# Routing raw rows, splitting the expert weights piecewise between attention units, and batching the routing 5, 5, 3, 3

### What is the reference?

```python
x = x + attention(_ln_c(x), ...)            # 4 heads of 32, softmax over the last axis, bias and gate
t = x.reshape(B, -1, D)                     # 8192 tokens, D = 128
xf = _ln_t(t)                               # (t - mean) / sqrt(var + 1e-5)
gate_logits = xf @ Wg + bg
top_w, top_i = top_k(gate_logits, 2); top_w = softmax(top_w)
for e in range(8):
    h = gelu(xf @ W1[e] + b1[e])            # 128 -> 512
    out = out + w_dense[:, e:e + 1] * (h @ W2[e] + b2[e])
t = t + out
```

### What was edited?

- `pay` holds the rows themselves: attention's residual is added in place in it (`xt` is now a view of `pay`), and the scatters carry raw rows with their `rstd` and `shift` in two more columns. The rows are normalised after they are loaded for a tile: half by VectorE (`normalise_first`, three tiles ahead), half by GpSimd (`normalise_second`, five tiles ahead, in place of one of the two clears in `pause`; the other is made smaller). ScalarE's `normalise_rows` is gone.
- The weights have memory of their own during attention. VectorE squares them in 8 pieces of 1,024 columns (steps 3 to 6), the scales follow in step 8, GpSimd writes the high halves in 16 pieces of 512 columns from step 9 on, and VectorE the low halves from step 10 on, three a step. ScalarE's `square_weights` and `high_weights` are gone.
- The batches are 5, 5, 3, 3 groups, up to 6 scatters a step in place of 5, one step earlier after a batch is ready.
- The last batch's statistics and scales are computed in the step before its logits are taken. GpSimd's wait for `totals_summed` before scatters is gone. A Gelu is called once on ScalarE behind the last gate exponential.

```diff
-    PHASES = ((0, 3), (3, 7), (7, 10), (10, 13), (13, 16))
+    PHASES = ((0, 5), (5, 10), (10, 13), (13, 16))
-        xt = sb("xt", [P, HALF, W])
+        pay = sb("pay", [P, HALF, ROW])
+        xt, rstd_row, shift_row = pay[:, :, 0:W], pay[:, :, W + 2], pay[:, :, W + 3]
-        PER_STEP = 5
+        PER_STEP = 6
...
-                            if step_no > PHASE_READY[k] + 5)
-                done = min(known, done + PER_STEP) if step_no <= LAST + 1 else known
+                            if step_no >= PHASE_READY[k] + 5)
+                done = min(known, done + PER_STEP) if step_no <= LAST else known
...
-                        if s == LAST + 2 and n == first:
-                            pool.wait_ge(totals_summed, len(PHASES))
...
+            def high_weight(j):
+                pool.wait_ge(hscale_ready, 1)
+                n = j // WP
+                nc.gpsimd.tensor_scalar(weight_piece(w_h, j), raw_piece(j), hscale[:, n:n + 1], None, ALU.mult).then_inc(w_high, 1)
...
+            def normalise_second(t):
+                pool.wait_ge(rows_loaded[t % IN_BUFS], 16 * (t // IN_BUFS + 1))
+                half = rows_in[t % IN_BUFS][:, 1]
+                nc.gpsimd.tensor_scalar(half[:, 0:W], half[:, 0:W], half[:, W + 2:W + 3], half[:, W + 3:W + 4],
+                                        ALU.mult, ALU.add).then_inc(rows_second, 1)
             def pause(t):
-                nc.gpsimd.memset(placed[:], 0.0)
-                nc.gpsimd.memset(ranked[:], 0.0).then_inc(paused, 1)
+                if t + AHEAD < TILES:
+                    normalise_second(t + AHEAD)
+                else:
+                    nc.gpsimd.memset(ranked[:, 0:P], 0.0)
+                nc.gpsimd.memset(placed[:, 0:P], 0.0).then_inc(paused, 1)
+                wait(pool, rows_second, min(t + AHEAD + 1, TILES))
...
-            def normalise_rows(g, first, stop):
-            def square_weights():
-            def high_weights():
...
+                if k == len(PHASES) - 1:
+                    nc.scalar.activation(gelu_start[:], identity[:, 0:1], ACT.Gelu)
...
+            def square_weight(j):
+                dve.wait_ge(ffn_in, 32)
+                chain.link(nc.vector.tensor_tensor_reduce(
+                    w_junk, raw_piece(j, 2 * NQ), raw_piece(j, 2 * NQ), scale=1.0, scalar=0.0, op0=ALU.mult, op1=ALU.add,
+                    accum_out=wsq_part[:, j // (WP // 2), j % (WP // 2):j % (WP // 2) + 1]))
+            def low_weight(j):
+                dve.wait_ge(w_high, j + 1)
+                n = j // WP
+                nc.vector.scalar_tensor_tensor(weight_piece(w_l, j), raw_piece(j), hscale[:, n:n + 1], weight_piece(w_h, j),
+                                               ALU.mult, ALU.subtract).then_inc(w_split, 1)
+            def weight_work(s, spot):
+                if SQUARES <= s < SQUARES + WP // 2 and spot < 2:
+                    square_weight(2 * (s - SQUARES) + spot)
+                if s == WSCALES - 1 and spot == 2:
+                    sum_weights()
+                for j in weight_pieces(s, WSCALES + 2)[spot:spot + 1]:
+                    low_weight(j)
...
+                if closing:
+                    group_statistics(fresh, 0, R)
+                    phase_variances(whole)
+                    phase_scales(whole, range(3))
...
+            def normalise_first(t):
+                dve.wait_ge(rows_loaded[t % IN_BUFS], 16 * (t // IN_BUFS + 1))
+                half = rows_in[t % IN_BUFS][:, 0]
+                nc.vector.tensor_scalar(half[:, 0:W], half[:, 0:W], half[:, W + 2:W + 3], half[:, W + 3:W + 4],
+                                        ALU.mult, ALU.add).then_inc(rows_first, 1)
...
-                    pe.wait_ge(rows_loaded[b], 16 * (t // IN_BUFS + 1))
+                    pe.wait_ge(rows_first, t + 1)
+                    pe.wait_ge(rows_second, t + 1)
```

More of the change, by code:

```diff
@@ L96, in build @@
     IN_BUFS = 8
+    AHEAD = 5
     YO_BUFS = 4
     GROUPS = HALF // R
-    PHASES = ((0, 3), (3, 7), (7, 10), (10, 13), (13, 16))
+    PHASES = ((0, 5), (5, 10), (10, 13), (13, 16))
     MOST = R * max(stop - first for first, stop in PHASES)
@@ L103, in build @@
     B2_ROWS = 65
-    WPIECE = E * HID // UNITS
+    WP = E * HID // NQ
+    SQUARES, WSCALES, WPIECES = 3, 8, 3
     assert W == P and H == P and 2 * C == P and HC == P and UNITS % 2 == 0
@@ L115, in sem @@
             return ctx.enter_context(nc.semaphore(name))
-        xt = sb("xt", [P, HALF, W])
+        pay = sb("pay", [P, HALF, ROW])
+        pay_i = pay[:].bitcast(I32)
+        xt, rstd_row, shift_row = pay[:, :, 0:W], pay[:, :, W + 2], pay[:, :, W + 3]
         shared = sb("shared", [P, HALF, W])
@@ L144, in build @@
         wg_sb = sb("wg_sb", [P, E])
-        wsq = sb("wsq", [P, 2])
+        wsq_part = sb("wsq_part", [P, 2, WP // 2])
+        wsq = sb("wsq", [P, 4])
         hscale = sb("hscale", [P, 4])
@@ L166, in build @@
         gate_e = sb("gate_e", [P, MOST])
+        gelu_start = sb("gelu_start", [P, 1])
         posf = sb("posf", [P, 2, MOST])
@@ L183, in build @@
         b1_sq = sb("b1_sq", [P, E * HB])
-        b1_sum = sb("b1_sum", [P, 1])
         bgate_all = sb("bgate_all", [P, E])
@@ L194, in build @@
         preamble_memory.close()
-        pay = sb("pay", [P, HALF, ROW])
-        pay_i = pay[:].bitcast(I32)
+        w_all = sb("w_all", [P, 4, E, HB, P], F16)
+        w_h, w_l = ([w_all[:, k + n] for n in range(2)] for k in (0, 2))
+        w_junk = w_all[:, 2].rearrange("p e b d -> p (e b d)").bitcast(F32)[:, 0:2 * NQ]
         attention_memory = ExitStack()
@@ L237, in sbm @@
             return ctx.enter_context(nc.sbuf_tensor(name, shape, dt))
-        w_h = [sbm(f"w{n}_h", [P, E, HB, P], F16) for n in (1, 2)]
-        w_l = [sbm(f"w{n}_l", [P, E, HB, P], F16) for n in (1, 2)]
+        other_half = sbm("other_half", [P, HALF, W])
         b2_row = sbm("b2_row", [B2_ROWS, E * P])
@@ L289, in build @@
         bias_in = sem("bias_in")
-        bias_ready = sem("bias_ready")
         wrep_transposed = sem("wrep_transposed")
@@ L321, in build @@
         wsq_ready = sem("wsq_ready")
-        b1_summing = sem("b1_summing")
-        b1_summed = sem("b1_summed")
+        wsq_taken = sem("wsq_taken")
         dve_step2 = sem("dve_step2")
@@ L332, in build @@
         scales_ready = sem("scales_ready")
-        xn_ready = sem("xn_ready")
+        rows_first = sem("rows_first")
+        rows_second = sem("rows_second")
         xn_turned = sem("xn_turned")
@@ L390, in group_after @@
             return u // 2 if u % 2 == 1 and 0 < u < UNITS else None
[L392 to L397, removed]
         def phase_rows(k):
@@ L423, in scatter_at, with weight_pieces, weight_piece, raw_piece @@
                 n -= 2 * rows_in_phase
+        def weight_pieces(s, first):
+            done = WPIECES * (s - first)
+            return range(max(0, min(done, 2 * WP)), max(0, min(done + WPIECES, 2 * WP)))
+        def weight_piece(w, j):
+            n, k = divmod(j, WP)
+            return w[n].rearrange("p e b d -> p (e b d)")[:, k * NQ:(k + 1) * NQ]
+        def raw_piece(j, size=NQ):
+            n, k = divmod(j, E * HID // size)
+            return w_raw[n].rearrange("p a r w -> p (a r w)")[:, k * size:(k + 1) * size]
         def attention_steps(step):
@@ L566, in _ @@
                 for f in range(2):
-                    for back, out_v in ((shared, outputs_v[0]), (pay, outputs_v[1])):
-                        sp.dma_start(back[f * C:(f + 1) * C, k, 0:W], out_v[f, :, k, :]).then_inc(y_in[c], 16)
+                    for back, out_v in ((shared, outputs_v[0]), (other_half, outputs_v[1])):
+                        sp.dma_start(back[f * C:(f + 1) * C, k, :], out_v[f, :, k, :]).then_inc(y_in[c], 16)
             for c in range(TC):
@@ L638, in scatter_rows @@
                 slot, i, opens = scatter_at(n)
-                if slot == 0 and i % R == 0:
-                    pool.wait_ge(xn_ready, i // R + 1)
                 if opens:
@@ L683, in step @@
                 scatter(range(first + 4, stop))
+                for j in weight_pieces(s, WSCALES + 1):
+                    high_weight(j)
+                    pool.wait_ge(w_high, j + 1)
             pool.wait_ge(x1_ready, CH)
             attention_steps(step)
-            def pause(t):
-                nc.gpsimd.memset(placed[:], 0.0)
-                nc.gpsimd.memset(ranked[:], 0.0).then_inc(paused, 1)
+            def normalise_second(t):
[3 more added lines that the diff above has]
+                                        ALU.mult, ALU.add).then_inc(rows_second, 1)
+            def pause(t):
+                if t + AHEAD < TILES:
[4 more added lines that the diff above has]
+                wait(pool, rows_second, min(t + AHEAD + 1, TILES))
                 pool.wait_ge(paused, t + 1)
@@ L703, in send_rows @@
                         yo[t % YO_BUFS][:, k, :], None).then_inc(y_sent[t % YO_BUFS], 16)
+            for t in range(AHEAD):
+                normalise_second(t)
```

(74 more changed lines are left out.)

8 lines of the change are left out of this document (removed).

### What does the profiler show before the change?

One profiled execution on the slowest core, in us unless ns is written; L12 is line 12 of the kernel. 1 busy time (PEld: TensorE's weight loads), 2 busy tenths in 40 slices (PEclk: granted clock), 3 DMA queues, 4 the chain that ended last, 5 costly groups with the idle time before them and its releaser, 6 DMA issues. The chain is left out here.

```text
span 860.5 us, 21328 instructions
## 1 busy us (share of the span) xinstructions
PE 610.5 (71%) x6740; PEld 496.8 (58%) x6740; DVE 646.2 (75%) x2355; ACT 599.0 (70%) x1557; POOL 409.6 (48%) x559
## 2 busy tenths in 40 slices
PE   0056899989988799888987410049999999998000
PEld 0012778778766677776766310038888888887000
DVE  4697588898986888987898379038888888899143
ACT  0384799998997799889888650038888888887000
POOL 4001022212356413556655648717888888888300
PEclk9987699997998889989998855569999999999555
DMA  9982980000000000000000112122332333332599
GB/s 200 224 181 80 174 47 2 2 1 2 5 30 26 20 2 10 26 29 27 30 26 30 37 34 82 44 67 62 96 88 82 90 89 88 87 81 69 112 207 288
DMA packets 61779, 62.02 MB, mean 72 GB/s; under 512 B 20804, under 2 KB 51588, under 8 KB 60007
## 3 DMA queue, kind: packets, MB, share of 16 engines
q1 hardware_dynamic: 51478, 42.38, 23.8%
q0 software_dynamic: 8800, 17.98, 6.2%
q10 hardware_dynamic: 1392, 0.30, 0.3%
HBM read 36.18 MB, written 25.26 MB: 71 GB/s over the span
## 5 line engine op out<-in xcount | busy, mean ns | idle before, releaser
L783 ACT ACTIVATE L<-L,lmin 128x128 f32<-128x128 f32 x512 | 159.8, 400 | 0.8 <-DVE lmin L990 0.6
L700 POOL DMA_INDIRECT expert_out<-yo,rows_all x142 | 139.2, 980 | 41.6 <-issue 21.4
L652 POOL DMA_INDIRECT routed<-pay,pos x128 | 135.8, 1061 | 41.1 <-issue 26.0
L631 POOL TENSOR_TENSOR og<-on,rden 128x256 f32<-128x256 f32 x64 | 39.4, 616 | 178.9 <-DVE on L1002 178.2
L875 ACT ACTIVATE hf<-S,b_sb,inv_hscale 128x256 f32<-128x256 f32 x214 | 105.2, 562 | 25.3 <-PE S L1440 25.2
L990 DVE CUSTOM_DVE_ANT_0 L<-S,biasN 128x128 f32<-128x128 f32 x512 | 115.0, 285 | 7.5 <-issue 6.9
L1237 DVE SCALAR_TENSOR_TENSOR hl<-hf,hscale,hh 128x512 f16<-128x512 f32 x142 | 106.8, 752 | 5.1
L975 DVE TENSOR_TENSOR pl<-PT,ph 128x512 f16<-128x512 f32 x128 | 84.9, 684 | 19.8 <-ACT ph L778 19.1
L620 POOL TENSOR_TENSOR xs<-x,xs 64x512 fp32r<-64x512 f32 x32 | 40.5, 1264 | 108.9 <-ACT xs L744 84.2
L1235 DVE TENSOR_SCALAR hh<-hf,hscale 128x512 f16<-128x512 f32 x142 | 73.7, 519 | 21.1 <-ACT hf L875 19.8
L1312 PEld LDWEIGHTS S<-k,q 32*128 32x128 f32 x1024 | 66.1, 196 | 35.0 <-ACT k L765 25.6
(11 more groups left out here) (232 smaller groups left out, 1722.5 us busy)
## 6 DMA issues: line engine op xcount, KB each, us to landing
rows_all<-routed SPq DMA_DIRECT2D x71, 132.0 KB
xt<-in_x SPq DMA_DIRECT2D x8, 512.0 KB, 12.5
shared<-in_L_conv_ln_w SPq DMA_DIRECT2D x8, 512.0 KB, 31.6
lnb_all<-in_L_conv_ln_b SPq DMA_DIRECT2D x8, 512.0 KB, 35.0
shared<-expert_out SPq DMA_DIRECT2D x16, 256.0 KB, 11.4
pay<-expert_out SPq DMA_DIRECT2D x16, 256.0 KB, 10.9
out<-xt SPq DMA_DIRECT2D x16, 256.0 KB, 9.3
expert_out<-yo,rows_all POOLq DMA_INDIRECT x142
```

The source lines that it names most:

```text
L652: pool.indirect_dma_start(routed, bass.IndirectOffsetOnAxis(ap=pos[:, slot, i:i + 1], axis=0), pay[:, i, :], None).then_inc(scattered[slot ...
L700: pool.indirect_dma_start(expert_out, bass.IndirectOffsetOnAxis(ap=row_place[t % IN_BUFS][:, k, W + 1:W + 2], axis=0), yo[t % YO_BUFS][:, ...
L783: last = nc.scalar.activation(L[p][:, h, i, :], L[p][:, h, i, :], ACT.Exp, scale=-1.0, bias=lmin[p][:, h * R + i:h * R + i + 1])
```

### What were the times without the change?

| quantity | value |
|---|---|
| median of 3 runs | 862.82 us (859.17 to 862.83) |
| profiled execution | 862.37 us, span 860.5 us |
| busy: PE, VectorE (DVE), ScalarE (ACT), GpSimd (POOL) | 610.5, 646.2, 599.0, 409.6 us |
| last matmul of an attention unit's output projection | 483.97 us |
| first matmul of a tile | 568.62 us |
| first read-back chunks | about 800 us |

### What was expected?

It took GpSimd's scatters to bound the stretch between attention and tiles, and TensorE to pace the tiles, GpSimd hardly resting. Sum: 862.8 - 16 + 1 + 8 - 6 + 1 = 851 us, between 839 and 864.

### Did it help?

New time over old: 1.146, so slower.

The kernel after takes 985.89 us (median of 10 runs, 983.56 to 990.57) against 860.75 us before (10 runs, 857.94 to 865.06): 1.146 times the time, 95% interval 1.143 to 1.149, or 125 us more. The profiled execution after spans 982.3 us, 121.8 us more than before.

The account below looks back on a forecast made before the run.

Parts of the forecast that it names:

- 16 us saved: Between attention and tiles: fewer scatters, no wait for totals, no low halves and no stretched scatters, about 16 us less together.
- 1 us returned: Between attention and tiles: normalising the first rows before TensorE may transpose them costs about 1 us.
- The scatters stretched to 5.19 and 4.10 us: Between attention and tiles: two scatters stretched from 0.97 us by VectorE's low halves; the stretching, 7.35 us in all, leaves.
- the wait of 6.26 us for the totals: Between attention and tiles: GpSimd stood 6.26 us until the last batch's totals were summed; the change drops this.
- 46 (2.5 us): Between attention and tiles: the change leaves 46 of 48 scatters in a row on GpSimd, about 2.5 us less.
- The tiles: 1 us: In the tiles on GpSimd: a 128x128 normalisation and smaller clear cost about what two clears did; 1 us allowed in all.
- The strongest way to slower: In the tiles: normalisations take GpSimd 0.25 us longer than clears, adding 18 us over 71 tiles, about 869 us; slower 0.11.
- 8 us lost on VectorE: In the attention: squares of about 1.1 us, low halves of about 0.6 and scales, some 21 us, lose an estimated 8.
- 6 us given back by ScalarE: Later in the attention: ScalarE's 64 normalisations and one batch less give back about 6 us.

### Why the prediction failed

The prediction was 851 us, a gain of 12; the kernel became 125 us slower. The main cause is one added wait in GpSimd's tile loop: the first indirect send of each tile waits for two semaphores in place of one. With that wait alone taken out of the kernel after, it took 917.25 us, 68.6 us less; with a second, long met wait alone put into the kernel before, that took 909.55 us, 49.7 us more.

- *The stretch between attention and tiles: 16 us saved, 1 us returned.* Right in the sum: it became 15.1 us shorter (85.3 to 70.2 us). The scatters stretched to 5.19 and 4.10 us, and the wait of 6.26 us for the totals, are gone. One term was wrong and made good by luck: from 539.4 us on 48 scatters still stand in a row, as before, and not 46 (2.5 us), but four more that had taken 1.58 to 1.67 us each came down to about 1 us (some 2.7 us in all).
- *The tiles: 1 us, because a normalisation and a small clear cost about what two clears did.* This is the step that failed most: the stage grew by 77.4 us. The comparison of the two operations was nearly right: with the wait taken out, normalisation and clear take 0.66 us from start to end, where the two clears took 0.58. What was left out of the sum is a line that the diff shows, the wait for `rows_second` ahead of the send. It makes GpSimd stand 0.76 us where it stood 0.28. And in the rhythm that results the normalisation meets VectorE's operations so that it takes 1.05 us. Both together are 1.0 us a tile, from 3.28 to 4.30 us, in 71 tiles. The strongest way to slower in the prediction named the right engine (GpSimd as the slowest in the tiles), with a quarter of the size and another reason (normalisations slower than clears).
- On the 1.05 us: the Trainium skill, page "SBUF — State Buffer", section "SBUF: two separate sides", says that VectorE and GpSimd share a pair of ports which one instruction holds to its end while the other blocks; on VectorE's side it names instructions in a two-port mode or with two inputs in SBUF. The traces agree in part: the normalisation takes 0.45 us with no VectorE operation beside it, and 1.05 us when it starts under a two-input operation of VectorE and a scaling of 0.48 us lies wholly inside it. But where it starts under such a scaling it takes only 0.52 us. That the port is what holds it was not tested by itself.
- *The tiles' next limit was missed as well.* With GpSimd's normalisation and its wait replaced by the old clears, the kernel took 922.55 us: VectorE was busy 77.6 of 80 us, after 70.95 in the kernel before. VectorE's 128x128 normalisation of 0.34 us a tile has no term in the sum. With the single wait the stage still lasts 10.2 us longer than before; GpSimd, TensorE and VectorE are all close to full there, and which one holds it stays open.
- *The attention: 8 us lost on VectorE, 6 us given back by ScalarE.* It lost 56.9 us. VectorE's share was under-sized: with its squares and low halves of the weights left out, the attention ended 14.8 us earlier. The squares took 1.43 us each on average and not 1.1, the low halves 0.73 (median) and not 0.6. The greater omission is GpSimd, whose added work the sum did not price at all here; it was busy only 22.55 of 100 us before. But its work stands in the loop: the gate of one unit, then `xs` (GpSimd's part of a later unit's input), then TensorE. Three high halves of 1.6 us, or a sixth scatter and its landing, stand between the two. With the high halves on ScalarE the attention ended 8.5 us earlier, though ScalarE paid 11.4 us of work for it. With five scatters in place of six, on top of that, it ended another 23.7 us earlier, of which 8.5 came back in the stretch behind it. Part of the loss is TensorE's clock, which no term foresaw: from step 10 on the same matmuls kept it busy 275.1 us at a granted clock of 0.85, where they had taken 260.0 us at 0.91. TensorE also rested more there, so this share may follow from the waits; it was not run alone. With the high halves on ScalarE and five scatters it was 264.4 us at 0.88. That ScalarE gives back 6 us no run shows.
- *Not settled:* the edits sum to 47 of the attention's 56.9 us (14.8 + 8.5 + 23.7), and they need not add. The new batches (5, 5, 3, 3) and ScalarE's freed time were not run alone. With the high halves on ScalarE and five scatters 24.7 us were still lost, 9 of them by the end of the steps with the squares.

### What carries over to other kernels?

Read a diff for its waits as for its operations: on GpSimd, count a second wait ahead of an indirect DMA as work of about half a microsecond (0.48 us in both kernels here), and write such sends so that they wait for one semaphore. An engine that is busy a quarter of the time may still lie on the loop; ask what stands between the operation that releases it and the one that others wait for, not how busy it is. Where the pacing engine is closely followed by others, an operation added to one of those can set the new pace: in the tiles before, TensorE was busy 79.8 of 80 us, GpSimd had no gap in its 3.11 us, and VectorE was busy 70.95 of 80 us.

### What did the runs show of the hardware?

- A second semaphore wait on GpSimd's indirect DMA cost 0.48 us (idle before it 0.28 us with one, 0.76 with two). It did so in two kernels and with two semaphores, in one of them long met. GpSimd's normalisation in the kernel after waits for three semaphores and starts 0.05 us after the send ahead of it has ended, so it is not every instruction with several waits. Why the send pays was not seen.
- A 128x128 float32 multiply and add on GpSimd took 0.45 us with no VectorE operation beside it, about 0.5 us when it started under a VectorE scaling, and 1.05 us in the rhythm of the tiles after; a 128x512 scaling to float16 took 1.57 us, where ScalarE took 0.71.
- The other way round, a VectorE scaling of 0.48 us took 1.18 us when both of GpSimd's clears fell wholly inside it.
- One added wait of 0.48 us cost 0.6 us a tile in the kernel before (3.11 to 3.72) and 1.0 us in the kernel after (3.28 to 4.30): in the kernel after, the shift changed which VectorE operations GpSimd's normalisation meets (1.05 us, and 0.52 without the wait).
